# Post-norm decoder layer on one core: first attention with separate query and key projections and 64x64 score products, and an interleaved feed-forward end

### Which function is being tuned?

```python
# first attention (x: 32 x 64 x 128; Wq, Wk, Wv: 128 x 1024)
q = shape_heads(x @ Wq); k = shape_heads(x @ Wk); v = shape_heads(x @ Wv)
scores = jnp.einsum('bhqd,bhkd->bhqk', q, k) + position_bias
weights = jax.nn.softmax(scores, axis=-1)
attn = jnp.einsum('bhqk,bhkd->bhqd', weights, v)     # heads concatenated
x = _layernorm(x + attn @ Wo)
# second (windowed, causal) attention over ctx_1024, 16 heads of 8
x = _layernorm(x + _L0_xattn_ref(x, ctx_1024, ...))
# feed-forward, one expert per sequence
logits = gelu(x[:, -1, :] @ Wp1 + bp1) @ Wp2 + bp2
sel = jnp.argmax(softmax(logits), axis=-1)
h = gelu(einsum('bsh,bhf->bsf', x, W1[sel]) + b1[sel][:, None, :])
out = (einsum('bsf,bfh->bsh', h, W2[sel]) + b2[sel][:, None, :]) @ Wo + bo
x = _layernorm(x + (x + 0.3 * out))                  # the feed-forward returns x + 0.3 out
```

### What was edited?

- The product of the query and key weights is gone. The two weights are split into a high and a low part as they come from memory, and `y_unit` projects queries and keys side by side (same number and size of matmuls). The scores are then 32 products per tile, 64 deep, 64x64, that use the array in quarters, instead of 8 products of 128x64 by 128x256.
- Score rows are now (sequence, query) and the score bank holds one half of the heads' parity. So V is laid out anew: each V block is copied out of PSUM by two ScalarE operations of 64 partitions x 512 instead of one of 128 x 512. The bias table is written to DRAM 64 times over and read back per sequence and query.
- In the odd step one of the four V blocks is projected ahead of the weights-times-V product, and its copy stands on ScalarE ahead of the copies `at`; the key product of the second attention takes the freed place. The output product waits for the first half of `at` alone at its start. VectorE does both `sub2` ahead of both `bias1`.
- In the feed-forward end the one-hot of each sequence's expert is spread over its tokens once, so that the bias of `down` is one matmul; VectorE's operations of neighbouring tiles alternate; the last scaling of tiles 10 to 15 goes to ScalarE; tile 7 is moved ahead of the third routing.

```diff
+TA = 10
...
-            return AV[:, u % 2, :]
+            return G[:, 1, :] if u == 0 else AV[:, u % 2, :]
...
-        scratch = nc.dram_tensor("rel_scratch", (H, NREL), F32).ap()
+        scratch = nc.dram_tensor("rel_scratch", (H, S, NREL), F32).ap()
...
-                sp.dma_start(wkt[:, js, :], din["WkT"][rows, :].rearrange("(j p) n -> p j n", p=P)).then_inc(s["c_m%d" % g], 16)
-                sp.dma_start(wqt[:, js, :], din["WqT"][rows, :].rearrange("(j p) n -> p j n", p=P)).then_inc(s["c_m%d" % g], 16)
+                sp.dma_start(wqk[:, 0, cols], din["Wq"][:, cols]).then_inc(s["c_m%d" % g], 16)
+                sp.dma_start(wqk[:, 1, cols], din["Wk"][:, cols]).then_inc(s["c_m%d" % g], 16)
...
-            for par in range(2):
-                sp.dma_start(bias[par * S:(par + 1) * S, :, :],
-                             bass.AP(scratch.tensor, par * NREL, [[1, S], [2 * NREL, J], [1, S]])
+            for b in range(2):
+                sp.dma_start(bias[b * S:(b + 1) * S, :, :, :].rearrange("p j a k -> p (j a) k"),
+                             bass.AP(scratch.tensor, S - 1, [[NREL - 1, S], [S * NREL, H], [1, S]])
...
-            def v_out(q, u):
+            def v_out(q, u, bank):
                 act.wait_ge(s["v_ps"], 4 * q + u + 1)
-                A(V[:, u // 2, (u % 2) * 512:(u % 2) * 512 + 512], v_bank(u), ACT.Copy).then_inc(s["v_sb"], 1)
+                par = u % 2
+                for b in range(2):
+                    A(V[par * S:(par + 1) * S, u // 2, b, :], bank[b * S:(b + 1) * S, :], ACT.Copy
+                      ).then_inc(s["v_sb"], 1)
...
+            def scale(t):
+                act.wait_ge(s["nb3_ok"], t - TA + 1)
+                cols = slice(t * D, (t + 1) * D)
+                A(x2[:, cols], x2[:, cols], ACT.Identity, bias=nb3[:, t:t + 1], scale=rs3[:, t:t + 1]
+                  ).then_inc(s["out2_ok"], 1)
...
+                if fill and odd:
+                    v_out(q + 1, 0, v_bank(0))
-                for b in range(2):
-                    act.wait_ge(s["av_ps"], 2 * t + b + 1)
-                    A(at[:, :, b, :], AV[:, b, :].rearrange("p (j q) -> p j q", j=J), ACT.Copy
+                for par in range(2):
+                    act.wait_ge(s["av_ps"], 2 * t + par + 1)
+                    A(at[:, par, :, :, :], AV[:, par, :].rearrange("p (m b q) -> p m b q", m=J // 2, b=2), ACT.Copy
...
                 def unit_out(f):
-                    if fill:
-                        y_out(q + 1, 2 + f) if not odd else v_out(q + 1, f)
+                    if fill and not odd:
+                        y_out(q + 1, 2 + f)
+                    elif fill and f < 3:
+                        v_out(q + 1, f + 1, v_bank(f + 1))
+                    elif fill:
+                        kt_out(q + 1, AV[:, 0, :])
...
             def ln3(t):
...
+                if t >= TA:
+                    pool.wait_ge(s["rs3_ok"], t + 1)
+                    pl.tensor_scalar(nb3[:, t:t + 1], mv3[:, t, 0:1], rs3[:, t:t + 1], -1.0, ALU.mult, ALU.mult
...
                 if prev:
                     sub2(t - 1, 0)
+                    sub2(t - 1, 1)
                 if nxt:
                     bias1(t + 1, 0)
-                if prev:
-                    sub2(t - 1, 1)
-                if nxt:
                     bias1(t + 1, 1)
...
+            def tile(t):
+                residual3(t)
+                if t:
+                    aggregate3(t - 1)
+                statistics3(t)
+                if t:
+                    variance3(t - 1)
+                if 2 <= t < TA + 2:
+                    scale(t - 2)
...
-            tile_add(6)
+            tile(6)
+            tile(7)
             route_probs(2)
             route_index(2)
...
             def y_unit(q, u):
 
-                for par in range(2):
-                    last = split3(y_bank(u)[:, par * PT:(par + 1) * PT], mhi[:, 2 * u + par, :], mlo[:, 2 * u + par, :],
+                cols = slice(u * P, (u + 1) * P)
+                for a in range(2):
+                    last = split3(y_bank(u)[:, a * PT:(a + 1) * PT], whi[:, a, cols], wlo[:, a, cols],
                                   xhi[:, :], xlo[:, :])
...
+            def scores1(t, c, ready=None):
                 need(pe, s["s2_in"], 2 * t - 2)
...
+                for j in range(J):
+                    for b in range(2):
+                        toks = slice(c * P + b * S, c * P + (b + 1) * S)
+                        for par in range(2):
+                            rows = slice(par * S, (par + 1) * S)
+                            last = mm(SC[b * S:(b + 1) * S, par, j * S:(j + 1) * S], Y[rows, 0, j, toks],
+                                      Y[rows, 1, j, toks], start=True, stop=True)
...
+                if fill and odd:
+                    pe.wait_ge(s["vbd_ok"], 2 * (t + 1))
+                    v_unit(q + 1, 0, v_bank(0))
...
-                pe.wait_ge(s["at_sb"], 2 * (t + 1))
                 for j in range(J):
+                    if j % 4 == 0:
+                        pe.wait_ge(s["at_sb"], 2 * t + j // 4 + 1)
...
-            for _ in range(8):
+            for _ in range(12):
                 mm(SC[:, 1, 0:P], warm[:, :], warm[:, :], start=True, stop=True)
-            pe.wait_ge(s["c_m0"], 32)
-            key_query(0)
...
-            pe.wait_ge(s["c_m1"], 32)
-            key_query(1)
...
-                for b in range(2):
-                    mm(down_bank(t)[b * S:(b + 1) * S, :], oht[g][0:E, i + b:i + b + 1].broadcast_to([E, S]), b2o[:, :],
-                       start=True, stop=False)
+                mm(down_bank(t), ohx[:, t * P:(t + 1) * P], b2o[:, :], start=True, stop=False)
```

More of the change, by code:

```diff
@@ L117, in build @@
         rel = sb("rel", [H, NREL])
-        bias = sb("bias", [P, J, S])
+        bias = sb("bias", [P, J, 2, S])
         maskadd = sb("maskadd", [P, NT, S])
         kmask = sb("kmask", [P, NT * S], U8)
-        mhi = sb("mhi", [P, H, D], F32R)
-        mlo = sb("mlo", [P, H, D], F32R)
+        whi = sb("whi", [P, 2, J * P], F32R)
+        wlo = sb("wlo", [P, 2, J * P], F32R)
         wvhi = sb("wvhi", [P, H * HD], F32R)
@@ L172, in build @@
         z2, x2s = sb("z2", [P, D]), sb("x2s", [P, D])
-        st1, st2, st3 = (sb(n, [P, 6]) for n in ("st1", "st2", "st3"))
+        st1, st2 = (sb(n, [P, 6]) for n in ("st1", "st2"))
+        st3 = sb("st3", [P, 2, 6])
         mv1, mv2 = (sb(n, [P, 2]) for n in ("mv1", "mv2"))
         ve1, ve2, rs1, rs2 = (sb(n, [P, 1]) for n in ("ve1", "ve2", "rs1", "rs2"))
-        mv3, ve3, rs3 = sb("mv3", [P, 2, 2]), sb("ve3", [P, 2]), sb("rs3", [P, 2])
+        mv3 = sb("mv3", [P, NT, 2])
+        ve3, rs3, nb3 = (sb(n, [P, NT]) for n in ("ve3", "rs3", "nb3"))
         half = sb("half", [P, 1])
@@ L399, in step @@
                 if not isinstance(t, int) or t >= 2:
-                    x2t_out(t - 2, G[:, 1, :] if odd and fill else AV[:, 0, :])
+                    x2t_out(t - 2, AV[:, 0, :])
                 if pre:
@@ L525, in _ @@
             choose(15)
-            for t in range(13, NT):
-                gelus(t)
+            gelus(13)
+            gelus(14)
+            scale(10)
+            gelus(15)
+            for t in range(11, NT):
+                scale(t)
         @block.gpsimd
@@ L574, in keep2, with spread_onehot @@
                 pl.tensor_tensor(x2[:, bass.ds(t * D, D)], x2s[:, :], x2s[:, :], ALU.add).then_inc(s["x2_keep"], 1)
+            def spread_onehot():
+                pool.wait_ge(s["oh_ok"], 1)
+                pool.wait_ge(s["kbd_ok"], 2 * NT)
+                n = GROUPS[0][1]
+                apart(pool, s["wait_apart"])
+                pl.tensor_copy(ohx[:, 0:n * S].rearrange("e (s q) -> e s q", q=S),
+                               oht[0][0:E, 0:n].unsqueeze(2).broadcast_to([E, n, S])).then_inc(s["ohx0_ok"], 1)
+                pool.wait_ge(s["ohx0_ok"], 1)
+                apart(pool, s["wait_apart"])
             def step(t, c, q, prev=True, nxt=True, fill=True):
@@ L618, in _ @@
             pl.tensor_tensor(pe_[:, :], ebase[:, :], lg[:, :], ALU.pow).then_inc(s["pexp_ok"], 1)
-            for t in range(6, NT):
-                ln3(t, t % 2)
+            for t in range(5, NT):
+                ln3(t)
         @block.vector
@@ L775, in route_onehot @@
                 v.transpose(oht[g][:, :], ohw[:, :]).then_inc(s["oh_ok"], 1)
+                if g:
+                    first = GROUPS[g][0]
+                    dve.wait_ge(s["oh_ok"], g + 1)
+                    v.tensor_copy(ohx[:, first * S:(first + n) * S].rearrange("e (s q) -> e s q", q=S),
+                                  oht[g][0:E, 0:n].unsqueeze(2).broadcast_to([E, n, S])).then_inc(s["ohx_ok"], 1)
             def b2_out():
@@ L926, in copy1, with residual3 @@
                 v.tensor_copy(wsel[:, t % WS, 1, :], w12[:, bass.ds(e, WEXP)]).then_inc(s["wsel1_ok"], 1)
[L928 to L932, removed]
+            def residual3(t):
                 dve.wait_ge(s["f_ps"], t + 1)
@@ L982, in _ @@
             route_onehot(2)
```

(102 more changed lines are left out.)

201 lines of the change are left out of this document (86 added, 115 removed).

### What did one profiled run look like?

How to read it: one execution, slowest core, us unless ns; L and a number is a source line. 1 busy time by engine, 2 the same in 40 slices (tenths; PEclk the granted TensorE clock), 3 DMA queues, 4 the chain that set the end, 5 groups by cost and what they waited for, 6 DMA issues and landing times.

```text
span 321.0 us, 10448 instructions
## 1 busy us (share of the span) xinstructions
PE 291.2 (91%) x3968; PEld 231.2 (72%) x3968; DVE 240.7 (75%) x669; ACT 193.9 (60%) x417; POOL 103.5 (32%) x164
## 2 busy tenths in 40 slices
PE   7699799989999999999999999999999797999890
PEld 6666677787768777877787778777877576877660
DVE  0567387969786979697969796979697977476585
ACT  2366556575756575656666566656575847698540
POOL 4004222423252325233433343234324233122333
PEclk9599999999999999999999999999999999999997
DMA  7440038000100010001000100010000001522211
GB/s 188 137 134 16 2 124 212 18 2 18 34 19 0 16 33 16 0 16 33 16 0 16 33 16 0 16 33 16 0 16 16 2 0 68 201 77 92 74 45 49
DMA packets 20135, 14.50 MB, mean 45 GB/s; under 512 B 4808, under 2 KB 18128, under 8 KB 20112
## 3 DMA queue, kind: packets, MB, share of 16 engines
q1 hardware_dynamic: 19568, 13.71, 14.3%
q10 hardware_dynamic: 416, 0.29, 0.4%
q0 software_dynamic: 128, 0.20, 0.3%
HBM read 9.45 MB, written 1.06 MB: 33 GB/s over the span
## 4 chain that ended last, share of the span: by engine, by line
PE 39%; DVE 29%; issue 14%; ACT 9%; POOL 4%; DMA 3%; DVEq 1%; SPq 0%; ACTq 0%; POOLq 0%
PE AV L994 7%; PE TR L1219 6%; PE AV L996 5%; PE AV L995 5%; PE G L1064 4%; DVE s L637 4%; DVE mx L680 4%; DVE s L685 3%; DVE s L673 3%; ACT at L414 3%; DMA w<-in_WqT 3%; PE TR L1254 2%; POOL rs L569 2%; DVE mx L644 2%; DVE vbd L692 2%
## 5 line engine op out<-in xcount | busy, mean ns | idle before, releaser
L562 POOL TENSOR_TENSOR p<-s,rc 128x512 f32<-128x512 f32 x32 | 33.4, 1043 | 42.7 <-DVE rc L662 42.7
L583 POOL TENSOR_TENSOR rs<-ve,half 128x1 f32<-128x1 f32 x16 | 8.8, 550 | 110.9 <-DVE ve L826 110.9
L324 ACT ACTIVATE Y<-AV 128x512 f32<-128x512 f32 x48 | 28.6, 597 | 24.9 <-PE AV L996 23.5
L1219 PE MATMUL TR<-wo,at 128*64 128x128 f32 x512 | 31.5, 276 | 5.9 <-ACT at L414 5.9
L1219 PEld LDWEIGHTS TR<-wo,at 128*64 128x64 f32 x512 | 27.6, 137 | 9.6 <-ACT at L414 9.6
L1037 PE MATMUL SC<-Y,xts 128*64 128x256 f32 x256 | 31.4, 386 | 2.1 <-DVE s L673 1.3
L994 PE MATMUL AV<-xhi,mhi 128*128 128x256 f32 x96 | 30.3, 315 | 0.0
L328 ACT ACTIVATE V<-AV 128x512 f32<-128x512 f32 x32 | 19.1, 596 | 15.8 <-PE AV L996 15.2
L995 PE MATMUL AV<-xlo,mhi 128*128 128x256 f32 x96 | 27.0, 281 | 0.0
L996 PE MATMUL AV<-xhi,mlo 128*128 128x256 f32 x96 | 26.9, 280 | 0.0
L1037 PEld LDWEIGHTS SC<-Y,xts 128*64 128x64 f32 x256 | 16.8, 136 | 12.3 <-DVE s L673 2.8
(11 more groups left out here) (181 smaller groups left out, 735.7 us busy)
## 6 DMA issues: line engine op xcount, KB each, us to landing
wsel<-w SPq DMA_DIRECT2D x14, 257.0 KB, 2.3
ctxt<-in_ctxT SPq DMA_DIRECT2D x8, 128.0 KB, 2.3
xk<-in_x SPq DMA_DIRECT2D x8, 128.0 KB, 2.2
w<-in_W SPq DMA_DIRECT2D x1, 1024.0 KB
wsel<-in_W2T SPq DMA_DIRECT2D x1, 1024.0 KB
out_x<-x SPq DMA_DIRECT2D x16, 64.0 KB, 1.5
xt_in<-in_xTr SPq DMA_DIRECT2D x7, 128.0 KB, 2.6
xts<-in_xT SPq DMA_DIRECT2D x7, 128.0 KB, 2.3
```

Source lines behind the costliest of these rows:

```text
L324: A(Y[:, :, u, :], y_bank(u).rearrange("p (a t) -> p a t", a=2), ACT.Copy).then_inc(s["y_sb"], 1)
L562: pl.tensor_tensor(p1[:, js, :, :].rearrange("p j b k -> p (j b) k"), s1[:, js, :, :].rearrange("p j b k -> p (j b) k"), rc1[:, js, :].rea ...
L1219: last = mm(TR[b * S:(b + 1) * S, 0, 0:D], at[:, j, b, :], wo[:, j, :], start=(j == 0), stop=(j == J - 1))
```

### How fast was the old version?

| what | before |
|---|---|
| median of three runs | 322.09 us |
| the profiled execution, its own time | 322.83 us |
| its span | 321.0 us |
| busy: PE / PEld / DVE / ACT / POOL | 291.2 / 231.2 / 240.7 / 193.9 / 103.5 us |
| chain that ended last, by engine | PE 39%, DVE 29%, issue 14%, ACT 9%, POOL 4%, DMA 3% |
| two steps of the loop (from the max of L680 at 139.88 us to that at 171.47 us in the chain) | 31.59 us |
| first transposition of weights (L1002) in the chain | 29.91 us |
| score products L1037, group | 256 records, 31.4 us busy |
| weights times V L1193 (64x64 by 64x64), group | 1024 records, 18.6 us busy |

### What was expected?

It took the start as bound by weight loads, the loop by VectorE, ScalarE and TensorE passing the chain, the end by VectorE. 322.1 - 3.5 (start) - 1 (loop) - 3 (end) = 314.6 us, range 308.5 to 320.5.

### What happened to the run time?

The edit cost 5.6% of the run time.

The changed kernel takes 340.36 us, the median of four runs (337.62, 338.28, 342.44, 342.47), against 322.05 us before: a ratio of 1.056 (1.052 to 1.060). It is slower, by 18.3 us. The profiled execution took 337.62 us with a span of 335.7 us, 14.7 us more than the 321.0 us before; the other two executions near 342.4 us ran at a lower granted TensorE clock (0.961 and 0.953 of full speed, against 0.981 and 0.978). The spread of the changed kernels goes with that clock, so I compare single steps, at clock 1.00 where not said otherwise, and give whole times beside them. The whole times are medians of all executions of a kernel; the ratios leave out the slow ones, those more than 1.5% above the fastest of the same kernel.

A forecast was written before the change was run, and what follows sets the result against it.

The forecast's parts named there:

- The odd step: Loop: output product starts 0.5 us sooner, 0.9 us V block leaves, against 2.4 us more ScalarE copying; net 0.3 us slower.
- The even step: Loop: both subtractions ahead of the bias fill a wait of VectorE; estimated 0.4 us saved.
- The strongest way to slower: Loop: ScalarE's doubled V copies hold each odd step by over 1.2 us, 8 times, ending at 324 us; slower 0.11.
- The start: Before the loop: without weight products, Y blocks start once half the weights arrived and split, 2 to 4 us sooner; 3.5 us off.
- The end: From the third routing: alternating tiles, moving tile 7 and six scalings to ScalarE take off about 3 us.
- The scores: Loop, TensorE: 64 short products cost 1.2 us a tile against 2.0 us before, mostly where TensorE has slack.

### Why was the prediction wrong?

The main cause of the slower kernel is ScalarE's doubled V copies in the odd step of the loop (a step works on one tile of 128 tokens; in the odd ones V of the next two tiles is projected in four blocks, and ScalarE copies each out of PSUM). With the change otherwise whole and each V block copied by one operation again (which leaves out the swap of partitions that the new layout needs), the odd step fell from 17.16 us to 14.95 us and the time from 340.4 us to 326.1 us; with the doubling alone put into the kernel before, the odd step grew from 15.39 us to 17.10 us and the time from 322 us to 336.6 us. Seven odd steps make 12 us by the second pair and 15.5 us by the first, of the 14.7 us by which the span grew.

- **The odd step, forecast 0.3 us longer, came out 1.77 us longer: the step that failed.** The forecast set a loss on ScalarE against two gains on TensorE. The loss was named and its price too (a copy of half the partitions takes as long: 0.590 us against 0.597 us; ScalarE busy 2.25 us more per odd step, forecast 2.4). What failed is what was set against it: 0.9 us of TensorE for the V block that leaves the stretch ahead of the second attention's scores, and 0.5 us for the first attention's output product, which starts after half of its copies `at`. From that output product to the second scores it took 6.76 us before and 8.41 us in the changed kernel, and still 6.81 us with one copy of each V block: the block that left gave nothing even there. Those scores stand behind the out product of the second attention, which waits for `ot`, a copy of 0.28 us on ScalarE, and `ot` now stands behind all V copies of the step. With one copy of each block TensorE waits 0.90 us there. With two, ScalarE has six V copies instead of three between `at` and `ot`: `ot` came 1.78 us later, and TensorE's saved time became waiting (busy 14.10 us of 17.17 us, before 14.64 of 15.40). The `at` copies came 0.5 us later, behind the V copy ahead of them, so the output product started 0.13 us later, not 0.5 us sooner. Moving `ot` ahead of the last V block's copies alone made the odd step 1.10 us shorter, which shows that the wait for `ot` was the path. Taken apart by the runs, the 1.77 us are 2.21 us for the doubled copies, 0.28 us for the rest of the change and 0.71 us back for VectorE's new order.
- **The even step, forecast 0.4 us shorter, came out 0.42 us longer.** Both subtractions of the second softmax ahead of the bias additions put the second one beside GpSimd's product for the key blocks (`kbd`), and it took 1.10 us instead of 0.69 us. With the order of before the even step was 16.18 us again. The forecast wanted to fill a wait of VectorE there; in the kernel before the four operations follow each other without one (they start at 156.47, 157.19, 157.80 and 158.40 us). The order's gain lies in the odd step: the second subtraction, which ScalarE's exponential waits for in the chain, comes one bias addition (0.69 us) sooner, and with the order of before that step was 0.7 us longer, with two V copies and with one. So the new order is worth 0.3 us a pair; that this is near the 0.4 us forecast is luck, since the gain came in the other step and for another reason.
- **The strongest way to slower was the one that happened**, and I gave slower 0.11. It was priced at 1.2 us for each of eight odd steps and 324 us in all; seven odd steps copy V and each lost 1.77 us, and the 324 us still held the gains of the start and the end, which did not come.
- **The start, forecast 3.5 us shorter, came out 1.5 us longer.** The first scores did end 1.8 us sooner, half of what was forecast. But the relative bias is now written to DRAM 64 times over, which took 7.43 us instead of 5.1 us, and the small loads of the second attention are issued behind it, so that its first key product waited 1.55 us for them; with these loads first the start was 2.06 us shorter. The sum had left the bias out.
- **The end, forecast 3 us shorter, came out 0.6 us shorter.** VectorE did become faster (0.95 us a tile instead of 1.29 us, which the forecast had read as 1.4), but the last scaling of a tile comes one tile later than before, so the store of tile 2 does, and on SyncE's queue the expert weights of tile 12 stand behind it (issued 4.6 us later, counted from the last step). TensorE waited 1.43 us for them and set the pace to the end. Another part lies in the last step, which took 16.22 us instead of 15.24 us: its second subtraction stands beside the new copy on GpSimd that spreads the one-hot over the tokens, and took 2.06 us. This is read from the trace; no run took it apart.
- **What the steps do not hold.** The scores cost what was forecast, 1.2 us a tile (they are 32 products; the forecast's 64 are their records). Median and profiled execution differ by 2.7 us. Two of four executions ran at clocks of 0.961 and 0.953 and took 4 to 5 us more than the others. In the kernel before the granted clock stays at 1.00 through the loop; in the changed kernel's profile it falls to 0.50 once, at 196 us, after waits for ScalarE, and costs nothing there. Where it fell in the executions without a profile stays open. One place is shown by the profile of the changed kernel with one copy of each V block, the longest of its four executions (333.04 us): there the clock was 0.50 from 307 us to the end, after a wait of TensorE for the expert weights of tile 12, and what follows the last max of the second attention took 44.7 us instead of 36.9 us in the changed kernel's profile.

### What carries over to other kernels?

Price a layout by what it does to the copies out of PSUM, in operations times free size, not in bytes: here a copy split by partitions cost its engine twice as much. Then look at what stands behind those copies in that engine's order; a small copy that another engine waits for (here `ot`, 0.28 us) turned the queue of an engine that was busy for 60% of the time into the path. And work taken from one engine in a stretch is a gain only if what that engine waits for there comes sooner as well: here a V block less in TensorE's stretch became 0.9 us of waiting for `ot`, even without the doubled copies.

### What did the runs show of the hardware that was not expected?

VectorE's subtraction of two SBUF tensors (128 x 512) took 1.10 us instead of 0.69 us beside GpSimd's product, while a bias addition that reads PSUM and one SBUF tensor took 0.69 us in that place in the kernel before. It is the second of two subtractions: the first, from 165.79 us, took 0.69 us, and the product of GpSimd that started beside it (at 165.88 us) took 1.06 us, where the product ahead of it took 0.61 us; that second product then held the second subtraction. The Trainium skill, page "SBUF — State Buffer", section "SBUF: two separate sides", says that VectorE and GpSimd share one port pair, that a VectorE operation with two SBUF inputs takes it against a GpSimd operation that reads SBUF, and that the other then blocks for the whole instruction. The trace agrees: the second subtraction ended 0.56 us after GpSimd's product, a little less than the time it takes alone. The last step of the changed kernel has the same, longer: GpSimd's copy of the one-hot (8 x 1664, 2.05 us) runs from 283.85 us to 285.90 us, and the second subtraction ends 0.54 us after it:

```profile
283.79 2.65 DVE L711 TENSOR_TENSOR s<-s,mx 128x512 f32<-128x512 f32 x2
```

In the kernel before these two took 1.28 us. No run here took GpSimd's work away.

TensorE's clock fell to half (1.2 of 2.4 GHz) inside the loop of the changed kernel and of most of its variants, never in that of the kernel before: with `ot` moved ahead, from 173.4 us, after TensorE had been busy for 0.13 us and 0.30 us of two windows of 0.80 us, and that even step took 17.93 us instead of 16.61 us. The Trainium skill, page "TensorE: Matmul & The Clock Gate", section "HAM oscillation — how this bites in real kernels", describes a like case: a kernel whose TensorE waits again and again for its input is throttled each time and starts the next piece of work at the low clock. The trace agrees in that the fall follows a stretch of waiting, and differs in "each time": another even step of the same profile (from 97.02 us), busy for 0.17 us and 0.26 us of the two windows in that place, kept the full clock and took 16.63 us, and so did the changed kernel's, busy for 0.13 us and 0.30 us there. What decides it, no run here shows.
